# Attention in a gated cross-attention block: o turned by the DMA queue instead of TensorE, tiles in a pipeline of halves

**Profiler page.** How to read it: one execution, slowest core, us unless ns; L and a number is a source line. 1 busy time by engine, 2 the same in 40 slices (tenths; PEclk the granted TensorE clock), 3 DMA queues, 4 the chain that set the end, 5 groups by cost and what they waited for, 6 DMA issues and landing times.

```text
span 807.9 us, 15479 instructions
## 1 busy us (share of the span) xinstructions
PE 775.9 (96%) x5744; PEld 449.4 (56%) x5744; DVE 651.4 (81%) x1150; ACT 468.8 (58%) x751; POOL 300.7 (37%) x247
## 2 busy tenths in 40 slices
PE   4889999999999999989999999999999999999995
PEld 4577777777777777634444444444444444444442
DVE  6797878877888778859969879789699698876865
ACT  2468886666666664455655465476566554654751
POOL 2343338999999997212103003003021030302100
PEclk9979999999999999999999999999999999999998
DMA  8055552334243231000200201202102003011011
GB/s 302 1 209 158 165 170 60 102 103 129 55 128 104 52 78 27 2 1 6 40 7 27 79 1 47 60 0 71 33 16 81 7 19 84 0 52 52 1 39 66
DMA packets 76578, 53.21 MB, mean 66 GB/s; under 512 B 61696, under 2 KB 62208, under 8 KB 76544
## 3 DMA queue, kind: packets, MB, share of 16 engines
q1 hardware_dynamic: 76544, 52.78, 22.4%
HBM read 29.69 MB, written 8.39 MB: 47 GB/s over the span
## 4 chain that ended last, share of the span: by engine, by line
issue 49%; POOL 7%; DVE 0%; POOLq 0%
POOL xs L1171 6%; DVE t L1359 0%; POOL grs L1180 0%; POOLq L1121 0%; POOLq L1171 0%; DVE t L1383 0%; POOL g_rs L1164 0%; POOL t L1159 0%; POOLq L1182 0%; POOLq L1169 0%; POOL t L1154 0%; DVE gr L1363 0%; POOLq L1179 0%; POOL t L1157 0%; POOLq L623 0%
## 5 line engine op out<-in xcount | busy, mean ns | idle before, releaser
L1207 PE MATMUL R<-wt,gw 128*128 128x512 f16 x1024 | 236.7, 379 | 0.0
L1277 ACT ACTIVATE gf<-Z 128x512 f32<-128x512 f32 x128 | 75.6, 591 | 177.5 <-PE Z L1196 177.5
L1207 PEld LDWEIGHTS R<-wt,gw 128*128 128x128 f16 x1024 | 99.5, 98 | 119.5 <-issue 0.8
L1321 DVE SCALAR_TENSOR_TENSOR gw<-gf,wsc,gw 128x512 f16<-128x512 f32 x128 | 103.1, 806 | 51.2 <-ACT gw L1283 51.1
L1196 PE MATMUL Z<-g_xt,wt 128*128 128x512 f16 x512 | 117.9, 379 | 1.1 <-PEq L623 1.1
L1196 PE MATMUL Z<-g_xt_odd,wt 128*128 128x512 f16 x512 | 117.7, 379 | 0.0
L1180 POOL TENSOR_TENSOR grs<-ge,neg_half 128x4 f32<-128x4 f32 x8 | 8.1, 1015 | 238.4 <-DVE ge L1355 238.4
L219 PE MATMUL psum<-xt,wq 128*128 128x256 f16 x768 | 95.1, 275 | 1.7 <-DVE pr L1060 1.6
L1283 ACT ACTIVATE gw<-gf,wsc 128x512 f16<-128x512 f32 x128 | 92.4, 722 | 4.4
L789 PE MATMUL psum<-wo,ot 128*128 128x512 f16 x384 | 88.3, 379 | 4.3 <-DVE ot L981 4.3
L1196 PEld LDWEIGHTS Z<-g_xt,wt 128*128 128x128 f16 x512 | 49.9, 98 | 62.0 <-issue 2.0
(11 more groups left out here) (153 smaller groups left out, 1126.7 us busy)
## 6 DMA issues: line engine op xcount, KB each, us to landing
xs<-x SPq DMA_DIRECT2D x16, 512.0 KB, 5.4
wt<-w_ffn SPq DMA_DIRECT2D x8, 1024.0 KB, 5.9
wc<-w_ffn SPq DMA_DIRECT2D x16, 512.0 KB, 3.6
out<-ob SPq DMA_DIRECT2D x28, 256.0 KB, 2.2
wt<-wk_t SPq DMA_DIRECT2D x1, 1024.0 KB, 6.6
wt<-wq_t SPq DMA_DIRECT2D x1, 1024.0 KB, 8.9
wt<-wv_t SPq DMA_DIRECT2D x1, 1024.0 KB, 11.9
wt<-wo_t SPq DMA_DIRECT2D x1, 1024.0 KB, 13.5
```

The source lines that it names most:

```text
L1207: last = mm(R[tt][:, :], gw[:, a, h, tt * P:(tt + 1) * P], wpr[:, h, :], start=(h == 0 and a == 0), stop=(h == HB - 1 and a == 1))
L1277: a_.activation(gf[:, h % GR], Z[h % NZ][:, :], ACT.Gelu, scale=1.0 / X_SCALE).then_inc(gelu_done, 1)
L1321: v.scalar_tensor_tensor(gw[:, 1, h, :], gf[:, h % GR], wsc[:, h:h + 1], gw[:, 0, h, :], ALU.mult, ALU.subtract).then_inc(gw_ready, 1)
```

**Starting point.**

| what | us |
|---|---|
| median of 3 runs (808.45 to 809.73) | 808.84 |
| the profiled execution | 809.43 |
| its span | 807.9 |
| TensorE busy | 775.9 (96%) |
| VectorE busy | 651.4 (81%) |
| ScalarE busy | 468.8 (58%) |
| GpSimd busy | 300.7 (37%) |

**Computes.**

```python
def reference(x, ctx, g_xattn, g_ffn, w_q, w_k, w_v, w_o, W_fc, ln_w, ln_b, W_proj):
    # x (2, 2048, 512), ctx (2, 77, 512), float32; 16 heads of 32; hidden 2048
    def attention(query, kv):
        q = (query @ w_q.T).reshape(B, T_q, 16, 32)
        k = (kv @ w_k.T).reshape(B, T_kv, 16, 32)
        v = (kv @ w_v.T).reshape(B, T_kv, 16, 32)
        attn = softmax(einsum('bqhd,bkhd->bhqk', q, k) * 32 ** -0.5)
        return einsum('bhqk,bkhd->bqhd', attn, v).reshape(B, T_q, 512) @ w_o.T
    def ffn(x):
        h = gelu(x @ absmean(W_fc).T)          # absmean: weights to -1, 0, 1 by the mean of |W|
        h = layernorm(h, ln_w, ln_b)
        return h @ absmean(W_proj).T
    x = x + tanh(g_xattn) * attention(layernorm(x), ctx)
    x = x + tanh(g_ffn) * ffn(layernorm(x))
    return x
```

**Patch.** The unit of the loop is now half a pair, that is one tile n. TensorE does in it scores of n, o times w_o of n-3, the turning of p of n-1, one half of q of the next pair, and p times v of n-1. The five banks beside the scores are given away for good: three for p (two of them also for p times v), one for q, one for o times w_o. x and q have two buffers each, one of which lies in a buffer of the feed-forward part that is free until then. o is split where it lies in SBUF, into `oh`, and turned by a DMA that SyncE issues in order with the turning of x and the loads; the last two tiles keep the turning on TensorE. The ternary weights begin at pair 2 instead of 4 (each matrix has its threshold of its own), with at most two chunks to a pair.

```diff
-            X0, V1, T0, T1, V0 = (psum[:, 512 * n:512 * (n + 1)] for n in range(3, 8))
+            T0, T1, T2, Q, O = (psum[:, 512 * n:512 * (n + 1)] for n in range(3, 8))
...
+                oh = sb(run, "oh", [P, 2, 2, D], f16)
...
-                CHUNKS = (0, 0, 0, 0, 2, 1, 2, 1, 2, 1, 2, 1, 2, 1, 1, 0)
+                CHUNKS = (0, 0, 1, 1, 1, 2, 1, 1, 1, 2, 1, 1, 1, 2, 1, 0)
...
 SyncE
                         def turn_x(i, s):
                             sp.wait_ge(ax_lo, 2 * (i - 2) + s + 1)
-                            sp.wait_ge(q_prod, 2 * i)
+                            sp.wait_ge(q_prod, 2 * i - 2)
...
+                        def turn_o(n):
+                            s = n % 2
+                            sp.wait_ge(oh_lo, n + 1)
+                            if n >= 2:
+                                sp.wait_ge(o_prod, n - 1)
+                            sp.dma_start_transpose(ot[:, s].rearrange("p a k n -> p (a k) n"),
+                                                   oh[:, s].rearrange("p a n -> p (a n)")).then_inc(o_turned[s], 16)
...
                         for i in range(NP):
-                            if i + 4 < NP:
-                                sp.wait_ge(x_in, 16 * i + 32)
-                                load_x(i + 4)
                             if i + 2 < NP:
                                 turn_x(i + 2, 0)
+                            if i:
+                                turn_o(2 * i - 2)
+                            if i + 2 < NP:
                                 turn_x(i + 2, 1)
+                            if i < PW:
+                                load_sum(2 * i + 1)
+                            if i + 5 < NP:
+                                sp.wait_ge(x_in, 16 * i + 48)
+                                load_x(i + 5)
+                            if i:
+                                for c in range(sum(CHUNKS[0:i - 1]), sum(CHUNKS[0:i])):
+                                    if c + 2 < NCHUNK:
+                                        load_chunk(c + 2)
                             if i < PW - 1:
                                 load_sum(2 * i + 2)
-                                load_sum(2 * i + 3)
-                            for c in range(sum(CHUNKS[0:i]), sum(CHUNKS[0:i + 1])):
-                                if c + 2 < NCHUNK:
-                                    load_chunk(c + 2)
+                            if i:
+                                turn_o(2 * i - 1)
...
 TensorE
-                        def one_pair(i, first=False, gammas=False):
...
+                        def half(i, s, par, n=None, gamma=None):
+                            n = 2 * i + s
+                            known = n if isinstance(n, int) else 4
+                            if known:
+                                pe.wait_ge(shifted, n)
+                                scores(i, s, par, sc_ps)
...
+                            if known >= 3:
+                                project_o(n - 3, 1 - s, pair=i - 2 + s)
+                            if known >= 1:
+                                transpose_p(n - 1, 1 - s)
+                            pe.wait_ge(q_ready, n + 2)
...
+                            project_q(i + 1, s, 1 - par, Q, turned=(known >= 2))
+                            if known >= 1:
+                                weigh_v(n - 1, 1 - s)
...
 ScalarE
+                        def o_high(n, s, pair, known):
+                            act.wait_ge(normed, n + 1)
+                            if known >= 2:
+                                act.wait_ge(o_turned[s], 16 * pair)
+                            a.mul(oh[:, s, 0], o[:, s], W_SCALE).then_inc(oh_hi, 1)
...
+                        def half(i, s, par, norm_ahead=True, sums=False):
...
+                            if known >= 2:
+                                o_high(n - 2, s, i - 1, known - 2)
+                            if known >= 3:
+                                o_out(n - 3, 1 - s, known - 3)
+                            if known >= 1:
+                                p_high(n - 1, 1 - s)
+                            exp(n, s)
+                            q_high(i + 1, s, 1 - par, Q)
+                            if norm_ahead:
+                                scale_x_on_act(i + AHEAD, s)
...
 VectorE
+                        def o_low(n, s):
+                            dve.wait_ge(oh_hi, n + 1)
+                            v.scalar_tensor_tensor(oh[:, s, 1], o[:, s], W_SCALE, oh[:, s, 0], ALU.mult, ALU.subtract).then_inc(oh_lo, 1)
...
+                        def half(i, s, par, stats, gamma=None):
...
+                            shift_scores(n, s)
...
+                            if known >= 2:
+                                o_low(n - 2, s)
+                            stats(i + 1, s)
+                            if known >= 1:
+                                p_low(n - 1, 1 - s)
+                            q_low(i + 1, s, 1 - par, Q)
+                            if known >= 1:
+                                norm_o(n - 1, 1 - s)
```

More of the change, by code:

```diff
@@ L207, in transpose_x, with project_q @@
                 last.then_inc(xt_prod, 1)
-            def project_q(i, half, to, blocks=(0, 1), turned=False, products=range(3)):
+            def project_q(i, half, par, to, turned=False):
                 if turned:
@@ L214, in project_q, with scores @@
                     nc.tensor.wait_ge(xt_ready, 2 * i + 2)
-                for t in (2 * half + k for k in blocks):
-                    for n in products:
-                        a, b = QKV_ORDER[n]
+                for t in range(2 * half, 2 * half + 2):
+                    for n, (a, b) in enumerate(QKV_ORDER):
                         for k in range(DB):
                             last = nc.tensor.matmul(to[:, (t % 2) * 2 * P:(t % 2 + 1) * 2 * P],
-                                                    wq[:, a, k, t * P:(t + 1) * P], xt[:, b, k, :],
+                                                    wq[:, a, k, t * P:(t + 1) * P], xts[par][:, b, k, :],
                                                     start=(n == 0 and k == 0), stop=(n == 2 and k == DB - 1))
-                if 1 in blocks and 2 in products:
-                    last.then_inc(q_prod, 1)
-            def scores(i, s, to):
+                last.then_inc(q_prod, 1)
+            def scores(i, s, par, to):
+                q = qs[par]
                 nc.tensor.wait_ge(q_ready, 2 * i + 2)
@@ L260, in q_low, with scale_x_on_act @@
                                                bank_[:, :], Q_SHIFT,
-                                               q[:, 0, 2 * half:2 * half + 2, :].rearrange("p t n -> p (t n)"),
+                                               qs[par][:, 0, 2 * half:2 * half + 2, :].rearrange("p t n -> p (t n)"),
                                                ALU.mult, ALU.subtract).then_inc(q_ready, 1)
-            def scale_x_on_act(i):
+            def scale_x_on_act(i, s):
                 nc.scalar.wait_ge(shift_ready, i - AHEAD + 1)
[L268 to L275, removed]
+                nc.scalar.wait_ge(ax_lo, 2 * i - 5 + s)
+                nc.scalar.wait_ge(ax_turned[s], 16 * i - 32)
+                tile = xs[:, ds(i, 1), s, :].rearrange("p a n -> p (a n)")
+                nc.scalar.activation(xn[:, s, :], tile, ACT.Identity, bias=shift[:, s:s + 1], scale=rs[:, s:s + 1])
+                nc.scalar.activation(axh[:, s, 0, :], tile, ACT.Identity, bias=shift[:, s:s + 1],
+                                     scale=rs[:, s:s + 1]).then_inc(ax_hi, 1)
@@ L436, in _ @@
                         pe.wait_ge(xt_ready, 4)
-                        scores(0, 0, sc_ps)
+                        scores(0, 0, 0, sc_ps)
                     @block.scalar
@@ L585, in build @@
                 branch = sb(run, "branch", [P, 2, D])
-                CHUNKS = (0, 0, 0, 0, 2, 1, 2, 1, 2, 1, 2, 1, 2, 1, 1, 0)
+                CHUNKS = (0, 0, 1, 1, 1, 2, 1, 1, 1, 2, 1, 1, 1, 2, 1, 0)
                 PT_BLOCKS = ((0, 4), (4, 8), (8, NJ))
[L590 to L610, removed]
+                P_BANKS = (T0, T1, T2)
+                V_BANKS = (T0, T1)
+                V_BOTH = psum[:, 3 * 512:5 * 512].rearrange("p (a c) -> p a c", a=2)[:, :, 0:8 * VW].rearrange(
+                    "p a (h c) -> p a h c", h=8)
+                GROUP = (Q, Q, sc_ps[:, 0:512], sc_ps[:, 512:1024])
+                OT_LAST, O_LAST = Q, sc_ps[:, 1024:1536]
+                NL = 2 * NP - 1
+                TURNS = 3
                 (maxd, shifted,
@@ L725, in _ @@
                                 x_low(i + 2)
+                            if i >= 2:
+                                add_branch(2 * i - 4)
                             if i + AHEAD < NP:
                                 rstd(i + AHEAD)
-                            if i:
-                                add_branch(i - 1, 0)
-                                add_branch(i - 1, 1)
+                            if i in (PW // 2, PW):
```

(149 more changed lines are left out.)

350 lines of the change are left out of this document (132 added, 218 removed).

**Estimate beforehand.** The prediction took TensorE to bound the attention, with the feed-forward part keeping its length: 808.8 - 18 (o's turning and wait removed) + 4 (tighter loop) = 795 us, range 787 to 806 us.

**After the run.** The kernel now needs 0.97% more time.

The changed kernel took 816.7 us (median of 4 runs, 815.71 to 818.86) and the kernel before, on the same chip, 809.0. The ratio is 1.0097 with a 95% interval of 1.0076 to 1.0118: slower by about 1%, or 7.7 us. The profiled execution of the changed kernel took 818.86 us.

A forecast was written before the change was run, and what follows sets the result against it.

The forecast's parts named there:

- TensorE sets the pace: Attention, 280 to 320 us: TensorE busy 39.59 of 40 us, so what leaves it there comes off the end.
- a pair loses 1.2 us of its work: Attention: o's turning and the wait for o's low half leave TensorE, about 1.2 us in each of 15 pairs, 18 us.
- the 4 us set against it for the tighter loop: Attention: some pairs lose part of their gain to late turned o or full engines, plus deeper-pipeline end costs; 4 us in all.
- named the queue: SyncE's queue: turned o must land within some 5 us, its like takes 3.2, sharing with loads and waits for GpSimd.
- GpSimd at 16.7 us to a pair: Attention: GpSimd busy 35.81 of 40 us, 16.7 us to a pair of about 17.4, its chunks spread better now.
- the strongest way to the other side: Turned o late in most halves through SyncE's queue: TensorE waits 1 us in each of 30 halves, giving 821 us.
- Filling and emptying: First and last tiles: the deeper pipeline costs a microsecond or two, counted within the 4 us.

**Why the prediction was wrong.**

The prediction was 795 us; the kernel took 816.7, slower than before, not faster.

**That TensorE sets the pace, and that a pair loses 1.2 us of its work, was right.** Before, a pair took 18.64 us. A half without waits now takes 8.68 us, a pair 17.36; the prediction had 17.4. So the gain was there to be had: 13 x (18.65 - 17.36) = 16.8 us in pairs 2 to 14, whose mean was 18.65 us before.

**The term that failed is the 4 us set against it for the tighter loop.** In the profiled executions this term was 26 us: 21.7 us in pairs 2 to 14 (247.4 us in place of 13 x 17.36 = 225.7) and 4.6 us in the first two pairs and from the last one on. These losses less the gain, 21.7 + 4.6 - 16.8, are the 9.5 us by which the attention grew in those executions; the medians differ by 7.7.

**The main cause of the slowdown, and the largest single part of the 26 us, is that the change ties TensorE to a GpSimd that is nearly full.** Two runs loosened this tie in different ways, and both came back to about the time of before. With the turning of o put ahead in SyncE's queue from pair 5 on and with four branch buffers in place of two, all work being done, the kernel took 810.0 us; with GpSimd's work on the weights cut to one instruction in three (the negative weights are left out) it took 808.6. Beside each of them the kernel before took about 809.5. So the tie is worth 7 to 8 of the 22 us between the prediction and the result, and 7 to 9 of the 26 us by the traces.

GpSimd was busy 161 of 187 us in the middle pairs, and where a pair has two chunks of ternary weights it runs late. In the kernel before it was busier still, 173 of 186 us, and TensorE didn't feel it: each pair took 18.64 us. Now its lateness arrives by two waits. First, the turned o lies in SyncE's queue behind a turning of x that waits for GpSimd's low half of x: o was ready at 163.90 us, its transfer was issued at 166.29, and TensorE waited 2.06 us. Second, ScalarE puts o's product into a branch buffer that GpSimd must first have emptied, and the split of p comes behind it: ScalarE waited 5.45 us and TensorE then 1.23 for p. One wait removed by itself helped less, since the other stayed: with TensorE not waiting for the turned o, and the two buffers left, the kernel took 813.0 us, pairs 5 to 14 took as long as in the changed kernel (186.9 and 187.2 us), and TensorE's waits for p doubled, from 4.4 to 8.9 us; with the turning of o put ahead in all pairs and nothing else, those pairs took 183.6 us and the kernel 818.7.

The queue also turns GpSimd's lateness back on itself. The loads of its chunks stand behind the turnings: where the queue had waited for the low half of x, the load of the next chunk went out only at 170.43 and 245.50 us, and GpSimd stood idle 6.59 and 5.91 us for it. The second time, the addition that ScalarE waited 5.45 us for came behind this chunk. In all GpSimd waited for its chunks in three places in the changed kernel (from 42 to 365 us), and nowhere in the kernel before:

```profile
POOL wt L705 <- DMA wc<-w_ffn: 18.6, 3, 6.6
```

This is read from the trace; no run gave the loads a place of their own.

**The prediction named the queue, and weighed it wrongly.** It saw GpSimd at 16.7 us to a pair, against a pair of 17.4, and it set the late o only as the strongest way to the other side, at 1 us in each half. What came was 6 waits of up to 2.1 us: four of them one or two pairs behind a pair with two chunks, one behind loads in pair 3, one at the end. It took an average for GpSimd where the pairs with two chunks matter, and it did not see the branch buffer at all.

**The rest is the loop itself. Its parts are smaller one by one and larger together, and they ate most of the gain.** With GpSimd's work cut, the kernel took 808.6 us, only 0.1% less than before, although 16.8 us were there to be had. (With o turned by TensorE in the same loop of halves, and no transfer of o at all, it took 816.9 us; but there each half has the turning of o again, 9.11 us in place of 8.68, and the branch buffer still waits for GpSimd.) By the trace of the changed kernel the loop's parts are these.

- Filling and emptying, 4.6 us: from the first scores to the start of pair 2 the kernel took 2.6 us less than before, and from pair 15 to the feed-forward part 7.1 us more (30.15 in place of 23.01). At the start of pair 15 two products with w_o and one tile's p are left over that the kernel before had behind it. In the first pairs, where that work is missing, TensorE doesn't gain as much, since it waits there for the shifted scores (2.7 us) and for p. The prediction gave this a microsecond or two. This was read from the traces; no run took it away alone.
- The scores of a pair's first tile wait for q, whose second half is made just one p-times-v product earlier: they start 0.31 to 0.40 us late in nearly every pair, some 4.5 us in 13. The prediction had no such wait.
- The two sums for the thresholds make TensorE wait 1.5 us each for VectorE; those halves took 10.54 and 10.55 us, 3.7 us above two of 8.68. With the lighter GpSimd, moving these sums behind the product with w_o changed 808.6 us to 807.0.
- One turned o, in pair 3, was issued as soon as it was ready, but with 2.5 MB of loads issued in the 6 us ahead of it landed only 6.4 us later; that half took 3.3 us more than 8.68. With TensorE not waiting for the turned o, pairs 2 to 4 took 3.3 us less.

What stays open is why the runs with o turned by TensorE spread from 812.9 to 817.8 us: only the fastest was profiled. The four branch buffers weren't tried without the new order in the queue. Nor was the loop tried with a shorter pipeline, so the 4.6 us of filling and emptying stand on the traces alone, as do the 4.5 us of the wait for q.

**What to carry to other kernels.**

When an engine off the critical path is nearly full, look up what each of its results holds up, before giving the critical engine a new dependency that passes through the same queue or the same buffer: here a queue that issues in order and a pair of buffers made GpSimd's late chunks into TensorE's waits. Taking the wait away at one of them alone gave 0.2 or 3.6 us back in the ten middle pairs, taking both away gave 7. Look as well at what the late engine itself gets through that queue: here its own loads. Price a deeper pipeline at both ends by counting which products are still to be done when the last tile starts, and don't assume that the start pays them back. And take work per pair at its worst, not at its mean, for an engine whose work is uneven.

**What the runs showed of the hardware.**

VectorE's split of o became slower when it read o from SBUF. Before, with o in a PSUM bank, it took 691 to 693 ns each time; the group of the changed kernel (60 to 320 us: busy, mean ns, idle time) shows 1112:

```profile
L1003 DVE SCALAR_TENSOR_TENSOR oh<-o,oh 128x512 f16<-128x512 f32 x27 | 30.0, 1112 | 0.9 <-ACT oh L898 0.9
```

Single ones took 0.68 us, and up to 2.07 us while GpSimd worked: the one of 1.91 us, from 237.88 to 239.79, ended 0.55 us after a GpSimd subtraction of two SBUF tiles (237.11 to 239.24). Four others, of 1.60 to 2.07 us, also ended 0.55 or 0.56 us after a GpSimd subtraction or addition of two SBUF tiles. With the lighter GpSimd the mean was 770 ns. The Trainium skill, SBUF — State Buffer, section "Who interferes with whom", says that a VectorE instruction with two SBUF inputs contends with a GpSimd instruction that reads SBUF, and one with at most one, outside the 2-port modes, doesn't. By that rule, which fits these rows, the change gave VectorE's split its second SBUF input. The slower split was not the main cost here: with the two waits opened the mean was still 1009 ns, and 6.8 us came back.

A wait of TensorE can cost more than its length. Behind the wait of 2.06 us the product with w_o took 4.45 us, and the granted clock in that stretch was 0.61, a mean of the 2.4 and the 1.2 GHz level; in the stretch ahead of it, the wait's own, where TensorE was busy 2.60 of 4.60 us, and in the one behind it the clock was 1.00 (stretches of the changed kernel):

```profile
166.00:170.60 4.60, 2.60 (x56) 2.05 (x54) 3.70 (x7) 1.38 (x3) 2.60 (x6) 1.00 1.14 155
170.60:175.00 4.40, 4.34 (x13) 1.68 (x14) 2.22 (x7) 1.26 (x3) 0.00 (x0) 0.61 0.98 291
175.00:180.00 5.00, 4.98 (x68) 4.57 (x66) 2.14 (x4) 4.29 (x7) 4.48 (x2) 1.00 0.63 130
```

The Trainium skill, TensorE: Matmul & The Clock Gate, section "What's actually happening", says that the clock has only these two levels, half and full. Not each wait had this price: behind a wait of 2.48 us, with the turning of o ahead in all pairs and four branch buffers, the product took 2.76 us. So a wait of 2 us may cost 2 us or nearly 4.

```profile
108.22 2.76 PE L806 MATMUL psum<-wo,ot 128*128 128x512 f16 x12 [2.48 <-DMA ot<-oh]
```
